# A graph attention layer on one core: attention for two graphs in odd steps, weights split in thirds at the beginning, and a new order of the last seven graphs

## What was changed

In odd steps PE now does the attention of two graphs, s-5 and s-4, one after the other, and in even steps none; projection out, addition and store come for graph s-5. ACT and DVE follow: two roundings of the attention's result, and two rests, in odd steps. The order of the four PSUM banks becomes one of 14 uses in two steps.

At the beginning, the weights of Q are loaded ahead of graph 2, the weights of Q and K are rounded in three parts of 128 output channels each, and PE, ACT, DVE and POOL have a written-out order in place of the steps -4 to -2.

At the end, the loop stops two steps earlier (at graph 125), and a written-out `finish` on PE, ACT and DVE follows. Three graphs (125, 126, 127) instead of two are turned by PE, and graph 124 is the last to go through DRAM. The copies of the turned tiles are dealt out between ACT (seven) and DVE (two).

```diff
-USES = ["av", "h_t", "qk0", "o", "qk1", "qk2", "v"]
-AHEAD = {"av": -4, "h_t": 4, "o": -4, "v": 2}
-BY_PE = 2
+EVEN_USES = ["h_t", "qk0", "o", "qk1", "qk2", "v"]
+ODD_USES = ["av0", "av1", "h_t", "qk0", "o", "qk1", "qk2", "v"]
+USES = [(0, name) for name in EVEN_USES] + [(1, name) for name in ODD_USES]
+AHEAD = {"av0": -5, "av1": -4, "h_t": 4, "o": -5, "v": 2}
+BY_PE = 3
...
             load_x(0)
             load_x(1)
+            load_weights("q", wq_t)
             load_x(2)
-            load_weights("q", wq_t)
             load_weights("k", wk_t)
...
 # PE
+            def finish():
+                g = graphs
+                make_scores(g - 2)
+                product_out(g - 7, o_bank(g - 7))
+                pe.wait_ge(s_out, g - 7)
+                pe.wait_ge(s_attn, tiles * (g - 3) + 1)
+                turn_tile(g - 3, 0, 0)
+                make_scores(g - 1)
+                pe.wait_ge(s_moved[(g - 6) % 2], landed(g - 6, 2))
+                attend_to(g - 6, av_bank(g - 6))
+                pe.wait_ge(s_v_raw, g)
+                pe.wait_ge(s_moved[(g - 5) % 2], landed(g - 5, 2))
+                attend_to(g - 5, av_bank(g - 5))
+                pe.wait_ge(s_out, g - 6)
+                pe.wait_ge(s_attn, tiles * (g - 3) + 2)
+                turn_tile(g - 3, 1, 1)
+                pe.wait_ge(s_last_act, 1)
+                product_out(g - 6, o_bank(g - 6))
+                pe.wait_ge(s_last_act, 2)
+                pe.wait_ge(s_attn, tiles * (g - 3) + 3)
+                turn_tile(g - 3, 2, 2)
+                product_out(g - 5, o_bank(g - 5))
+                pe.wait_ge(s_biased, quads * g)
+                pe.wait_ge(s_fetched_last, DMA)
+                attend_to(g - 4, av_bank(g - 4))
+                for t in range(tiles):
+                    pe.wait_ge(s_attn, tiles * (g - 2) + t + 1)
+                    turn_tile(g - 2, t, t)
+                pe.wait_ge(s_last_act, 3)
+                attend_to(g - 3, av_bank(g - 3))
+                pe.wait_ge(s_out, g - 5)
+                product_out(g - 4, o_bank(g - 4))
+                product_out(g - 3, o_bank(g - 3))
+                pe.wait_ge(s_last_act, 5)
+                pe.wait_ge(s_last_dve, 1)
+                pe.wait_ge(s_out, g - 4)
+                attend_to(g - 2, av_bank(g - 2))
...
             def step(s):
                 pair_ahead = there(first_of(s) + PAIR)
-                if there(s - 4):
-                    attend(s)
+                if s % 2 and there(s - 5):
+                    attend(s, "av0")
+                    attend(s, "av1")
                 if there(s):
                     make_scores(s)
...
-                if there(s - 4):
+                if there(s - 5):
                     project_out(s)
...
-            for s in range(-4, graphs):
+            transpose_h(-4)
+            transpose_h(-3)
+            project_qk(-2, 0)
+            project_qk(-2, 1)
+            transpose_h(-2)
+            project_qk(-2, 2)
+            project_v(-2)
+            project_qk(-1, 0)
+            transpose_h(-1)
+            project_qk(-1, 1)
+            project_qk(-1, 2)
+            project_v(-1)
+            for s in range(graphs - 2):
                 step(s)
...
 # ACT
+            def finish():
+                g = graphs
+                exponentials(g - 3, (11,))
+                fetch(g - 5)
+                copy_v(g - 2)
+                exponentials(g - 2, range(8))
+                round_o(g - 6)
+                exponentials(g - 2, (8,))
+                copy_tile(g - 3, 0, 0)
+                round_o(g - 5)
+                exponentials(g - 2, (9, 10))
+                copy_tile(g - 3, 1, 1)
+                exponentials(g - 2, (11,))
+                exponentials(g - 1, range(8))
+                round_o(g - 4)
+                copy_tile(g - 3, 2, 2)
+                copy_tile(g - 2, 0, 0)
+                round_o(g - 3)
+                exponentials(g - 1, (8,))
+                copy_tile(g - 2, 2, 2)
+                exponentials(g - 1, (9, 10, 11))
+                round_o(g - 2)
+                copy_tile(g - 1, 0, LAST_TILES[0])
+                copy_tile(g - 1, 1, LAST_TILES[1])
...
-                if there(s - 3):
+                if s % 2 == 0 and there(s - 3):
                     fetch(s - 3)
-                if there(s - 4):
-                    round_o(s)
+                if s % 2 and there(s - 5):
+                    round_o(s - 5)
                 if there(s + 1):
                     copy_v(s)
+                if s % 2 and there(s - 4):
+                    round_o(s - 4)
...
+                if s % 2 and there(s - 3):
+                    fetch(s - 3)
...
-            for s in range(-4, graphs - 1):
-                if s < -1:
-                    round_weight("qkv"[s + 4])
+            round_h(-4)
+            round_weight("q", 0)
+            round_h(-3)
+            round_weight("q", 1)
+            round_weight("q", 2)
+            for c in range(tiles):
+                round_weight("k", c)
+            copy_qk(-2, 0)
+            round_weight("v", 0)
+            copy_qk(-2, 1)
+            round_h(-2)
+            copy_qk(-2, 2)
...
 # DVE
-                if there(s - 4):
-                    rest_of_o(s)
+                if s % 2 and there(s - 5):
+                    rest_of_o(s - 5)
+                    rest_of_o(s - 4)
...
-            for graph in range(3):
-                first_statistics(graph)
-            rest_of_weight("q")
+            first_statistics(0)
+            first_statistics(1)
             rest_of_h(-4)
+            rest_of_weight("q", 0)
+            rest_of_h(-3)
+            first_statistics(2)
+            rest_of_weight("q", 1)
+            rest_of_weight("q", 2)
             first_statistics(3)
-            first_statistics(4)
-            rest_of_weight("k")
-            rest_of_h(-3)
-            first_statistics(5)
-            rest_of_weight("v")
+            for c in range(tiles):
+                rest_of_weight("k", c)
+            rest_of_weight("v", 0)
             rest_of_h(-2)
+            first_statistics(4)
+            first_statistics(5)
...
```

More of the change, by code:

```diff
@@ L26 @@
 BANKS = 4
-USES = ["av", "h_t", "qk0", "o", "qk1", "qk2", "v"]
-AHEAD = {"av": -4, "h_t": 4, "o": -4, "v": 2}
-BY_PE = 2
-LAST_TILES = (0, 2, 1)
+EVEN_USES = ["h_t", "qk0", "o", "qk1", "qk2", "v"]
[3 more added lines that the diff above has]
+BY_PE = 3
+LAST_TILES = (0, 2, 1)
+TURN, SCORE = "turn", "score"
+TILE_BANKS = {3: ((TURN, 2), (TURN, 0), (TURN, 0)), 2: ((SCORE, 0), (SCORE, 1), (SCORE, 2)),
+              1: ((SCORE, 0), (SCORE, 1), (SCORE, 2))}
+AV_BANKS = {6: (TURN, 3), 5: (TURN, 1), 4: (SCORE, 3), 3: (TURN, 3), 2: (TURN, 1)}
+LAST_AV_BANKS = ((TURN, 3), (TURN, 2), (SCORE, 0))
+O_BANKS = {7: (TURN, 0), 6: (TURN, 2), 5: (TURN, 1), 4: (TURN, 2), 3: (TURN, 0), 2: (SCORE, 3), 1: (TURN, 0)}
 EXP_ORDER = [t * 4 + j for half in (0, 2) for t in range(3) for j in (half, half + 1)]
 def turn(step, name):
-    return step * len(USES) + USES.index(name)
+    return step // 2 * len(USES) + USES.index((step % 2, name))
 def first_of(step):
@@ L181, in in_bank, with last_bank, o_bank @@
         def in_bank(step, name):
[L182 to L190, removed]
+            if step < 0 and name == "h_t":
+                return ps_scores[step % quads]
+            return ps_turn[turn(step, name) % BANKS]
+        def last_bank(kind_and_number):
+            kind, number = kind_and_number
+            return ps_turn[number] if kind == TURN else ps_scores[number]
+        def o_bank(graph):
+            if graphs - graph in O_BANKS:
+                return last_bank(O_BANKS[graphs - graph])
+            return in_bank(graph + 5, "o")
         def squares_of(bank):
@@ L197, in attn_tile, with weight_parts, channels, av_bank @@
             return attn_t[:, graph % 2, :, t * quads:(t + 1) * quads, :]
+        def weight_parts(n, c):
+            return w_names.index(n) * tiles + c + 1 if n in "qk" else qk_tiles + w_names.index(n) - 1
+        def channels(n, c):
+            return slice(c * 128, (c + 1) * 128) if n in "qk" else slice(0, width)
+        def av_bank(graph):
+            if graphs - graph in AV_BANKS:
+                return last_bank(AV_BANKS[graphs - graph])
+            return in_bank(first_of(graph) + 5, f"av{graph % 2}")
         def by_tile(bank):
@@ L234, in step @@
                     load_adj(s + 3)
-                if there(s - 4):
-                    store(s - 4)
+                if there(s - 5):
+                    store(s - 5)
                 if there(s + 10):
@@ L269, in _ @@
                 load_x(graph)
-            for s in range(graphs - BY_PE):
+            for s in range(graphs - 2):
                 step(s)
-            put_aside(graphs - BY_PE - 1)
-            store(graphs - BY_PE - 4)
             fetch_last(graphs - BY_PE - 1)
-            for graph in range(graphs - BY_PE - 3, graphs):
+            for graph in range(graphs - 7, graphs):
                 store(graph)
```

(185 more changed lines are left out.)

99 lines of the change are left out of this document (16 added, 83 removed).

## The computation

```python
def _L0_gnn_ref(x, encoding_bias, Wq, Wk, Wv, bv, Wo, bo):
    q = (x @ Wq.T).reshape(B, N, NUM_HEADS, HEAD)
    k = (x @ Wk.T).reshape(B, N, NUM_HEADS, HEAD)
    v = (x @ Wv.T + bv).reshape(B, N, NUM_HEADS, HEAD)
    a = jnp.einsum('bnhd,bmhd->bhnm', q, k) * SCALE + encoding_bias[:, None, :, :]
    pad_mask = jnp.all(a == 0, axis=-1)
    a = jnp.where(pad_mask[..., None], -jnp.inf, a)
    a = jnp.nan_to_num(jax.nn.softmax(a, axis=-1))
    o = jnp.einsum('bhnm,bmhd->bnhd', a, v).reshape(B, N, HIDDEN)
    return o @ Wo.T + bo
h = jnp.maximum(_layernorm(x, axis=-1), 0.0)
x = x + _L0_gnn_ref(h, adj, Wq, Wk, Wv, bv, Wo, bo)
```

## Where the time went without the edit

| what | value |
|---|---|
| time, median of 3 runs | 1135.81 us (1134.93 to 1136.28) |
| the profiled execution | 1134.16 us, span 1132.3 us |
| granted PE clock, mean | 0.995 |
| busy: PE, DVE, ACT, POOL | 97%, 93%, 79%, 73% of the span |
| busy from 200 to 600 us: PE, DVE, ACT, POOL | 400.00, 386.91, 325.70, 304.10 of 400 us |
| busy from 1110 to 1120 us: PE, DVE, ACT | 6.54, 5.40, 1.97 of 10 us; granted clock 0.76 |
| one step of the steady part on the chain of waits | 8.48 us (6.33 of them projections) |
| chain of waits by engine | PE 92%, DMA 3%, DVE 2%, ACT 2% |

### Its profile

One profiled execution on the slowest core, in us unless ns is written; L12 is line 12 of the kernel. 1 busy time (PEld: TensorE's weight loads), 2 busy tenths in 40 slices (PEclk: granted clock), 3 DMA queues, 4 the chain that ended last, 5 costly groups with the idle time before them and its releaser, 6 DMA issues.

```text
span 1132.3 us, 37819 instructions
## 1 busy us (share of the span) xinstructions
PE 1099.1 (97%) x12312; PEld 1020.9 (90%) x12312; DVE 1058.2 (93%) x4234; ACT 890.3 (79%) x3849; POOL 825.7 (73%) x1159
## 2 busy tenths in 40 slices
PE   5799999999999999999999999999999999999986
PEld 4799999999999999999999999999999999999975
DVE  3899999999999999999999999999999999999995
ACT  3787887887887887887887887787887887887872
POOL 4587777777777777777777777777777777777752
PEclk9999999999999999999999999999999999999998
DMA  5377877877777778777777777777777777777763
GB/s 184 91 225 239 257 228 240 256 229 245 252 228 243 248 235 242 255 225 247 256 223 244 254 226 247 245 230 243 251 232 243 237 246 241 236 249 232 234 205 114
DMA packets 148099, 262.14 MB, mean 232 GB/s; under 512 B 16320, under 2 KB 131776, under 8 KB 147904
## 3 DMA queue, kind: packets, MB, share of 16 engines
q1 hardware_dynamic: 129904, 161.41, 41.7%
q10 hardware_dynamic: 18000, 98.31, 30.6%
HBM read 135.40 MB, written 124.26 MB: 229 GB/s over the span
## 4 chain that ended last, share of the span: by engine, by line
PE 92%; DMA 3%; DVE 2%; ACT 2%; SPq 1%; issue 1%; ACTq 0%
PE ps_turn L409 69%; PE ps_scores L457 9%; PE ps_turn L467 9%; PE ps_turn L422 5%; DMA aside<-turned 1%; ACT probs L624 1%; DVE scores L754 1%; DMA x_in<-in_x 1%; DMA attn_t<-aside 0%; DVE turned L772 0%; ACT o_hi L645 0%; SPq L229 0%; DVE o_lo L794 0%; ACT qk_t L601 0%; SPq L209 0%
## 5 line engine op out<-in xcount | busy, mean ns | idle before, releaser
L624 ACT ACTIVATE probs<-scores,minus_max 128x128 f32<-128x128 f32 x1536 | 597.3, 393 | 89.8 <-DVE minus_max L754 89.8
L317 POOL TENSOR_TENSOR probs<-probs,factor 128x512 f32<-128x512 f32 x381 | 385.7, 1040 | 270.6 <-DVE factor L787 270.6
L754 DVE CUSTOM_DVE_ANT_0 scores<-ps_scores,adj_in 128x128 f32<-128x128 f32 x1536 | 333.6, 286 | 4.6 <-PE ps_scores L457 4.5
L624 ACT ACTIVATION_READ_ACCUMULATOR probs<-scores,minus_max 128x1 f32 x1536 | 293.8, 191 | 0.0
L772 DVE STREAM_TRANSPOSE turned<-probs 128x1536 f32<-128x1536 f32 x126 | 222.9, 1769 | 0.0
L763 DVE TENSOR_REDUCE max_abs<-scores 128x12 f32<-128x1536 f32 x128 | 221.7, 1732 | 0.0
L409 PE MATMUL ps_turn<-h_hi,w_q_hi 128*128 128x256 f32 x576 | 167.0, 290 | 5.0 <-DVE h_lo L741 5.0
L409 PE MATMUL ps_turn<-h_hi,w_k_hi 128*128 128x256 f32 x576 | 166.3, 289 | 4.9 <-DVE h_lo L741 4.9
L409 PE MATMUL ps_turn<-h_hi,w_q_lo 128*128 128x256 f32 x576 | 162.7, 282 | 0.0
L409 PE MATMUL ps_turn<-h_lo,w_q_hi 128*128 128x256 f32 x576 | 162.5, 282 | 0.0
L409 PE MATMUL ps_turn<-h_hi,w_k_lo 128*128 128x256 f32 x576 | 162.0, 281 | 0.0
(11 more groups left out here) (69 smaller groups left out, 2375.2 us busy)
## 6 DMA issues: line engine op xcount, KB each, us to landing
aside<-turned SPq DMA_DIRECT2D x504, 192.0 KB, 5.3
attn_t<-aside ACTq DMA_DIRECT2D x125, 768.0 KB, 5.5
x_in<-in_x SPq DMA_DIRECT2D x128, 192.0 KB, 5.4
out_rows_dram<-out_rows SPq DMA_DIRECT2D x128, 192.0 KB, 4.6
adj_in<-in_adj SPq DMA_DIRECT2D x128, 64.0 KB, 5.2
attn_t<-aside SPq DMA_DIRECT2D x1, 768.0 KB, 4.5
w_q<-in_L_gnn_Wq SPq DMA_DIRECT2D x1, 576.0 KB, 5.2
w_k<-in_L_gnn_Wk SPq DMA_DIRECT2D x1, 576.0 KB, 6.7
```

The source lines that it names most:

```text
L317: nc.gpsimd.tensor_tensor(probs[:, b, of, :], probs[:, b, of, :], factor[:, b, of].unsqueeze(2).to_broadcast([128, quads, nodes]), ALU.mul ...
L624: last = nc.scalar.activation(probs[:, b, h, :], scores[:, b, h // quads, h % quads, :], ACT.Exp, scale=-1.0, bias=minus_max[:, b, h // qu ...
L754: last = nc.vector.tensor_tensor_reduce(out=scores[:, graph % 2, t, j, :], in0=ps_scores[j][:, t * nodes:(t + 1) * nodes], in1=adj_in[:, p ...
```

## Forecast, written ahead of the run

The prediction took PE to bound the steady part at 8.48 us a step (DVE 8.20), and ACT to bound the changed end. Savings of 3 (steady), 5 (beginning) and 7 us (end) sum to 15 us: 1121 us, range 1114 to 1129.

## On the chip

Change in run time: -1.7%.

The changed kernel takes 1116.24 us (median of four runs, 1114.65 to 1116.80) where the kernel before takes 1135.51 us: a ratio of 0.9828, 95% interval 0.9811 to 0.9845, or 19.3 us less.

What follows compares the result with a forecast made beforehand.

Steps and rivals of the forecast that it cites:

- the turn between full-width and 32-wide products: Steady part: two attentions in a row save only part of this PE turn, 0.05 us a pair, 3 us over 62 pairs.
- the steps behind DVE-bound: Beginning: first scores come about 5 us earlier, and the steps behind them, bound by DVE, shift with them.
- the third graph's turn on TensorE: End: turning graph 125 on PE removes its DRAM way, 6.88 us out and 4.52 us back, and DVE's 1.70 us turn.
- ACT as the new bound of the end: End: ACT then bounds; about 28 us from the last two scores where it was 36, so 7 us off.
- The way to slower: Odd steps: bunched rests and roundings make DVE wait on ACT; 1 us lost a pair gives about 1151 us; slower 0.04.

## Afterwards

### Why the prediction was right, and which step missed

The forecast was 15 us less, 1121 us, from three stretches: 3 us in the steady part, 5 us at the beginning, 7 us at the end. The measured 19.3 us less (1116.24 us) lies inside the range of 1114 to 1129 us. The main cause is three separate savings on the path that sets the end, placed by TensorE's first score matmul of the same graph in both traces: 4.9 us at the beginning, where projections start 6.3 us earlier; 8.0 us from graph 5 to graph 125, where TensorE changes its tile shape once less in two steps; and 6.6 us behind that, where the new order gives TensorE other work during the last DMAs. With one of them undone at a time, or with the new end alone, the parts come to 5.8, 4.3 and 6.6 us of run time.

- **That TensorE bounds the steady part, and that neighbouring attentions save only a turn between matmul shapes: right. Which turn, and its size, missed.** The forecast named the turn between full-width and 32-wide products and gave it 0.05 us a pair of steps, 3 us in all, a size read from no row. That turn is paid as often as before, at 0.27 us into the attentions and 0.26 us into the scores. What a pair has one fewer of is the change between two 32-wide shapes, from the attention's 128x32 tiles to the scores' 32x128. A pair of steps fell by 0.12 us, from 16.96 to 16.84 us, and the changed kernel's lead over the kernel before grew by 8.0 us over 60 pairs, 0.13 us each. With the scores put between the two attentions the pair took 16.96 us again and the kernel 5.7 us more, so being neighbours is the cause, not both standing in one step. The size could have been read before: fours of 32-wide matmuls start 0.11 us apart within an attention, and 0.22 us apart where the scores follow; the difference, 0.11 us, with 0.02 us at the head of the block, is what a change of shape costs. The Trainium skill's page "TensorEngine Tiling (Array Packing)", section Key Properties, says that changing the tiling mode, not just the tile, drains TensorE. This trace agrees in that a change of mode costs 0.11 us.
- **Not foreseen: the pair's DMAs.** The last odd step issues two 768 KB fetches 1.1 us apart; the write of graph 124 behind them took 9.4 us from issue until its fetch could start, against 7.3 us with one attention a step, and TensorE idled 2.33 us for it (1.31 us in a second profile). With one attention a step, beginning and end kept, the kernel lost 4.3 us, not 8: the end was 1.7 us shorter, and that run's first steps were 1.0 us shorter for a reason that no run shows (between the two profiled executions the loss is 5.5 us). So the pairing's gain in the steps is partly given back at the end.
- **The beginning: size right, and the path up to the first scores; the pace behind them misread.** The forecast had projections near 10 us and the first scores 5 us earlier. They came at 9.70 us and 4.8 us earlier. With the old beginning put back the kernel took 5.8 us more; which of the load order, the thirds and the new orders of the engines gave how much was not separated. The forecast called the steps behind DVE-bound. They are as long as before (41.7 us for five, against 41.8), so the lead is kept, but ACT has the largest share of their chain of waits: 16.2 us before and 21.0 us after, where DVE has 8.8 and 10.5 us.
- **The end: the size near (7 us forecast, 6.6 us measured with the new end alone), by luck, as the cause was misjudged.** The forecast credited the third graph's turn on TensorE, which takes graph 125's way through DRAM off the path. With graph 125 sent through DRAM again in the new order, the kernel took only 1.2 us more, within the spread of its runs, and TensorE reached that graph's attention with no wait. The order gave most: TensorE has projections and turns to do while the DMAs run. Before, it stood still for graph 125, and the work behind the wait ran at a granted clock of 0.50: one projection took 3.22 us, one attention 1.44 us and the three turns 2.08 us, where the changed kernel's take 1.56, 0.84 and 1.46 us. That is 2.9 us which the forecast did not price. How much of the end's gain is clock and how much is order was not separated by a run.
- **ACT as the new bound of the end: only in part, and its sum did not add up.** The terms named, 9.2 us of exponentials, 4 us of copies and 10 us behind them, make 23.2 us, and not the 28 us that the forecast went on with; the rest was given to nothing. From the scores of graph 126 to the end it took 30.8 us, and ACT stood idle for 2.1 us of it, waiting for the attention of graph 124 that came through DRAM.
- **The way to slower, DVE waiting on ACT in odd steps:** such waits appeared (8.9 us between 200 and 1000 us, 45 times, none over 0.2 us), but TensorE, the bound, waited for nothing in that stretch.

### What to carry to other kernels

Where TensorE is the bound, count its changes of tile shape a step and order products so that equal shapes are neighbours; read the price from the starts of single records around a change, not from the length of the whole block. At the end of a pipeline, the order in which the bounding engine takes its remaining work can hide a slow path as well as removing it; read the granted clock behind each pause there, as work at half the clock adds to what the pause costs. Work bunched to save on one engine also bunches its DMAs: look for what stands behind them in the queue.

### What the runs showed of the hardware that was not expected

- A change of shape from 128x32 to 32x128 tiles costs 0.11 us more than the next four of the same shape (0.22 against 0.11 us), both before and after.
- A 768 KB write behind two 768 KB fetches issued 1.1 us apart landed in 6.6 to 7.3 us (median of its four parts, four traces); behind one fetch it landed in 5.4 to 5.5 us (three traces).
- A pause of TensorE was followed by half the clock in some traces and not in others. In the kernel before, after 6 us with 2.66 us of work, TensorE ran the next 6 us at a granted clock of 0.50. In the changed kernel the same work ran at 1.00, though 2.33 us without work stood in its end too; with graph 125 sent through DRAM again in the same order, the clock was 0.50 from 1090 to 1096.5 us, behind a pause of 1.16 us.
